# Filler matmuls around the first row loads and at the end of a fused attention and expert layer, with the last batch's experts reordered

## What was changed

Thirty filler matmuls go to TensorE's list ahead of its first wait for the row loads, and two half-height ones behind most of the first scores. In the last body the last values product comes first; the experts of batch 6 begin earlier, go to the D ring and are spread over body slots 8 to 24. The last batch's experts come in a new order over both rings, and VectorE sums them in one loop after all else.

```diff
 PV_PHASE = 3
-WARM_FIRST, WARM_LAST = 40, 10
+WARM_FIRST, WARM_LAST, WARM_COPY = 40, 10, 2
+WARM_LOADS, WARM_MAXIMA, WARM_SLOTS = 30, 2, 5
 GATE_STEPS = 17
...
-FIRST_BODY = {"xn_t": 42, "q": 45, "k": 48}
-LAST_BODY = {"e1a": 1, "e1b": 1, "e2a": 2, "e2b": 2, "e3a": 17, "e3b": 17}
-LAST_BATCH = {"e1b": "e2a", "e2a": "e3a", "e2b": "e1b", "e3a": "e2b"}
+FIRST_BODY = {"xn_t": 42, "q": 45, "k": 48, "rows0": 53}
+SOON = {"e0a": 51, "e0b": 51, "e1a": 57, "e1b": 57}
+LAST_BODY = {"e2a": 8, "e2b": 10, "e3a": 22, "e3b": 24}
+LAST_BATCH = ("e1a", "e2a", "e3a", "e0a", "e0b", "e1b", "e2b", "e3b")
+EARLY_BIASES = ("e0a", "e0b", "e1a")
+BIAS_BESIDE = {"e2a": "e1b", "e3a": "e2b"}
+LAST_AT = 35
...
               "split0", "mix3", "mix0")
+POOL_LATE = ("split1", "x_bias", "mix1", "split2", "norm2", "split3", "mix2", "mix3", "mix0", "late1")
+POOL_LAST = ("x_bias", "late2", "norm2", "late3", "mix0")
 POOL_FIRST = ("split0", "qsplit", "ksplit")
...
-    def slot_of(body, slot, name):
-        return {-1: FIRST_BODY, B: LAST_BODY}.get(body, {}).get(name, slot)
+    def place_of(slot, name, b, lag):
+        if b == B - 1 and name[0] == "e":
+            return B, LAST_AT + LAST_BATCH.index(name)
+        if b == B - 2 and name in SOON:
+            return B - 1, SOON[name]
+        if b == B - 2 and name in LAST_BODY:
+            return B, LAST_BODY[name]
+        return b - lag, FIRST_BODY.get(name, slot) if b - lag == -1 else slot
+    placed = [(place_of(slot, name, b, lag), name, b) for slot, name, lag, _ in TASKS for b in range(B)]
...
-        return [(LAST_BATCH.get(name, name) if body + lag == B - 1 else name, body + lag)
-                for slot, name, lag, _ in TASKS if slot_of(body, slot, name) == s and 0 <= body + lag < B]
+        return [(name, b) for place, name, b in placed if place == (body, s)]
+    def summed_last(name, b):
+        return b == B - 1 and name[0] == "e" and name[1] != "0"
...
-        def ring_of(name, b):
+        def ring_of(name, b, body):
             if b == B - 1 and name[0] == "e":
-                return "A" if name[1] == "0" else "D"
-            if b == B - 2 and name == "e3a":
-                return "A"
+                return "A" if name in ("e0a", "e0b", "e2b", "e3b") else "D"
+            if body >= B - 1 and name[0] == "e":
+                return "D"
             return next(ring for _, other, _, ring in TASKS if other == name)
...
                 for name, b in tasks_at(body, s):
-                    place = a_place if ring_of(name, b) == "A" else d_place
+                    place = a_place if ring_of(name, b, body) == "A" else d_place
                     place[name, b] = len(place)
...
                 pool.wait_ge(gate, GATE_STEPS * (b + 1))
-                raw = slice(4 if (f"e{t}a", b) in d_at else 0, NE)
-                pool.tensor_tensor(prod[:, t % 2, raw, :], prod[:, t % 2, raw, :],
-                                   combine_w[:, b % 2, t, raw].unsqueeze(2).to_broadcast([P, raw.stop - raw.start, P]),
-                                   ALU.mult).then_inc(mixed, 1)
-                pool.wait_ge(mixed, n + 1)
+                if (f"e{t}b", b) in a_at:
+                    raw = slice(4 if (f"e{t}a", b) in d_at else 0, NE)
+                    four = [P, raw.stop - raw.start, P]
+                    pool.tensor_tensor(prod[:, t % 2, raw, :], prod[:, t % 2, raw, :],
+                                       combine_w[:, b % 2, t, raw].unsqueeze(2).to_broadcast(four),
+                                       ALU.mult).then_inc(mixed, 1)
+                    pool.wait_ge(mixed, n + 1)
+                    steps = 1
+                else:
+                    steps = 2
                 pool.tensor_tensor(sum4[:, :, :], prod[:, t % 2, 0:4, :], prod[:, t % 2, 4:8, :], ALU.add)\
-                    .then_inc(mixed, 1)
+                    .then_inc(mixed, steps)
                 pool.wait_ge(mixed, n + 2)
...
             for body in BODIES[1:]:
-                for name in POOL_FIRST if body == -1 else POOL_ORDER:
+                for name in {-1: POOL_FIRST, B - 1: POOL_LATE, B: POOL_LAST}.get(body, POOL_ORDER):
                     if name == "biases" and body == 0:
...
                     b = body - 1 if name == "mix0" else body - 2
-                    if name == "mix0" and 0 <= b < B or name in ("mix1", "mix2", "mix3") and 0 <= b < B - 1:
+                    if name == "mix0" and 0 <= b < B or name in ("mix1", "mix2", "mix3") and 0 <= b < B - 2:
                         mix(b, int(name[-1]))
+                    if name.startswith("late"):
+                        mix(B - 2, int(name[-1]))
...
                     for name, b in tasks_at(body, s):
-                        if (name, b) in a_at:
+                        if (name, b) in a_at and not summed_last(name, b):
                             take_task(b, name)
...
-            def last_sums(half):
+            def last_sums():
                 b = B - 1
-                for e in range(4 * half, 4 * half + 4):
+                dve.wait_ge(y_free, 16 * b)
+                dve.wait_ge(gate, GATE_STEPS * B)
+                for e in range(NE):
                     for t in range(1, QT):
-                        at = d_at[f"e{t}{'ab'[half]}", b]
-                        bank = d_bank[at % ND]
-                        if e % 4 == 0:
-                            dve.wait_ge(d_filled, at + 1)
-                            if half:
-                                d_taken(dve, f"e{t}a", b)
-                        else:
-                            dve.wait_ge(last_mixed[t], 3 * half + e % 4)
-                        step = V.scalar_tensor_tensor(
-                            out=y[:, t, :], in0=bank[:, P * (e % 4):P * (e % 4) + P], scalar=combine_w[:, b % 2, t, e:e + 1],
-                            in1=y[:, t, :] if e else x1[:, b % 2, t, :], op0=ALU.mult, op1=ALU.add)
-                        step.then_inc(last_mixed[t] if e % 4 < 3 else d_done, 1)
+                        name = f"e{t}{'ab'[e // 4]}"
+                        if e % 4 == 0 and (name, b) in a_at:
+                            a_made(dve, name, b)
+                        elif e % 4 == 0:
+                            d_made(dve, name, b)
+                        if e > 0:
+                            dve.wait_ge(last_mixed[t], e)
+                        V.scalar_tensor_tensor(
+                            out=y[:, t, :], in0=e_tile(name, b)[:, P * (e % 4):P * (e % 4) + P],
+                            scalar=combine_w[:, b % 2, t, e:e + 1],
+                            in1=y[:, t, :] if e else x1[:, b % 2, t, :], op0=ALU.mult, op1=ALU.add)\
+                            .then_inc(last_mixed[t], 1)
...
                                             ALU.subtract).then_inc(dve_centred, 1)
+                        if s == VAR2_AT + 1 and b == B - 1:
                             dve.wait_ge(dve_centred, 2)
...
                     for name, b in tasks_at(body, s):
-                        if b == B - 1 and name in ("e3a", "e3b"):
-                            if name == "e3a":
-                                dve.wait_ge(y_free, 16 * b)
-                                dve.wait_ge(gate, GATE_STEPS * B)
-                            last_sums("ab".index(name[2]))
-                        elif (name, b) in d_at and not (b == B - 1 and name[0] == "e"):
+                        if (name, b) in d_at and not summed_last(name, b):
                             take_task(b, name)
...
                             gate_step(b, s - GATE_AT)
+            last_sums()
...
-            def keep_warm(moving, n):
+            def keep_warm(moving, n, bank=a_bank[0]):
                 for _ in range(n):
-                    T_.matmul(a_bank[0][:, 0:moving.shape[-1]], identity_bf[:, :], moving, start=True, stop=True)
+                    T_.matmul(bank[:, 0:moving.shape[-1]], identity_bf[:, :], moving, start=True, stop=True)
...
                 strip, pair, queries = strip_of(idx)
+                if u == 0:
+                    keep_warm(warm_tile[:, :], WARM_LOADS, pv_bank)
                 if idx == 0:
...
+            def fill_half():
+                for _ in range(WARM_MAXIMA):
+                    T_.matmul(pv_bank[:, 0:3 * P], identity_bf[0:64, :], warm_tile[0:64, 0:3 * P], start=True, stop=True)
...
+            biased = set()
...
                 T_.matmul(bank[:, :], ones3[rows, :], eb_rows[rows, :], start=True, stop=False)
+                biased.add((name, b))
...
                 if name[0] == "e":
-                    paired = b < B - 1
-                    if not paired:
+                    if (name, b) not in biased:
                         expert_biases(b, name)
-                    elif name[2] == "a":
-                        expert_biases(b, name)
+                    if b < B - 2 and name[2] == "a":
                         expert_biases(b, name[:2] + "b")
+                    if b == B - 1 and name in BIAS_BESIDE:
+                        expert_biases(b, BIAS_BESIDE[name])
```

(15 more changed lines are left out.)

## What the kernel has to compute

```python
# x: [8, 512, 128] f32; 16 heads of 8; 8 true experts and 2 null ones, top 2
x = x + attention(layernorm(x))          # q, k, v, o with scales and biases, softmax over 512 keys
h = layernorm(x)
gate_probs = softmax(h @ gate_w.T + gate_b)            # 10 per token
weights, selected = top_k(gate_probs, 2)
combine_w = normalised weights of the selected true experts   # 8 per token
expert_out = einsum('td,edh->teh', h, expert_w) + expert_b
x = x + einsum('te,teh->th', combine_w, expert_out)
```

## The kernel as it stood

| Engine | Busy us | Share |
|---|---|---|
| TensorE (PE) | 457.8 | 92% |
| VectorE (DVE) | 428.4 | 86% |
| ScalarE (ACT) | 336.1 | 67% |
| GpSimd (POOL) | 277.0 | 55% |

### One profiled run, no edit

The page is one execution under the profiler, slowest core; times in us unless marked ns, Lnnn a source line. Parts: engine busy times, 40 slices in busy tenths (PEclk is TensorE's granted clock), DMA queues, the critical chain, the costliest instruction groups (busy, mean ns, idle before and its releaser), DMA issues.

```text
span 500.0 us, 8457 instructions
## 1 busy us (share of the span) xinstructions
PE 457.8 (92%) x2802; PEld 143.8 (29%) x2802; DVE 428.4 (86%) x914; ACT 336.1 (67%) x643; POOL 277.0 (55%) x418
## 2 busy tenths in 40 slices
PE   5489998899999999999999999999999999999795
PEld 4121322322233322332233222332233223222331
DVE  7889889999999899989999999989899998930365
ACT  3026888787778767776778677777777677777220
POOL 7748271345464666647674666547543374336473
PEclk9675999999999999999999999999999999999879
DMA  8301100200021002200120002200220000000000
GB/s 259 125 21 53 60 1 24 91 24 3 13 86 40 3 10 83 67 1 3 52 85 22 3 24 70 67 2 1 71 85 3 3 23 3 3 2 22 1 16 26
DMA packets 19497, 19.38 MB, mean 39 GB/s; under 512 B 3831, under 2 KB 17021, under 8 KB 19454
## 3 DMA queue, kind: packets, MB, share of 16 engines
q1 hardware_dynamic: 18654, 18.19, 11.0%
q10 hardware_dynamic: 800, 0.66, 0.4%
HBM read 3.23 MB, written 2.10 MB: 11 GB/s over the span
## 4 chain that ended last, share of the span: by engine, by line
PE 73%; DVE 14%; ACT 10%; issue 2%; POOL 0%; DMA 0%; DVEq 0%; POOLq 0%; ACTq 0%
PE pv_bank L864 22%; PE a_bank L840 15%; DVE neg_max L641 9%; PE d_bank L851 7%; PE d_bank L940 7%; ACT probs L575 7%; PE a_bank L940 6%; PE a_bank L907 3%; PE d_bank L882 2%; ACT xn_t L538 2%; PE d_bank L936 2%; PE d_bank L927 1%; PE d_bank L911 1%; PE a_bank L827 1%; PE d_bank L917 1%
## 5 line engine op out<-in xcount | busy, mean ns | idle before, releaser
L641 DVE TENSOR_REDUCE neg_max<-d_bank 128x1 f32<-128x512 f32 x512 | 324.7, 680 | 24.9 <-PE d_bank L851 24.4
L575 ACT ACTIVATE probs<-a_bank 128x512 f32<-128x512 f32 x512 | 275.7, 597 | 69.9 <-PE a_bank L840 68.9
L851 PE MATMUL d_bank<-k_rows,q_rows 64*128 64x512 bf16 x512 | 165.7, 395 | 11.3 <-DMA k_rows<-qk_parts 7.8
L840 PE MATMUL a_bank<-q_rows,k_rows 64*128 64x512 bf16 x512 | 160.3, 387 | 12.6 <-ACT probs L575 7.9
L864 PE MATMUL pv_bank<-probs,v_ones 128*32 128x512 f32 x1024 | 137.3, 608 | 0.5 <-ACT ctx_raw L534 0.5
L840 PEld LDWEIGHTS a_bank<-q_rows,k_rows 64*128 64x128 bf16 x512 | 34.6, 94 | 167.5 <-ACT probs L575 121.8
L449 POOL TENSOR_TENSOR prod<-prod,combine_w 128x512 f32<-128x512 f32 (+1 forms) x29 | 31.9, 1100 | 73.3 <-DVE prod L679 70.9
L538 ACT COPY prod<-a_bank 128x512 f32<-128x512 f32 x31 | 18.2, 586 | 39.7 <-PE a_bank L940 39.7
L423 POOL TENSOR_TENSOR max_parts<-neg_max,zeros 128x16 bf16<-128x16 f32 x32 | 7.1, 222 | 66.8 <-DVE neg_max L641 66.7
L851 PEld LDWEIGHTS d_bank<-k_rows,q_rows 64*128 64x128 bf16 x512 | 34.3, 94 | 32.7 <-DVE neg_max L641 23.0
L940 PE MATMUL d_bank<-w_exp,xn_t 128*128 128x512 f32 x66 | 38.6, 669 | 0.0
(11 more groups left out here) (117 smaller groups left out, 477.0 us busy)
## 6 DMA issues: line engine op xcount, KB each, us to landing
q_rows<-qk_parts SPq DMA_DIRECT2D x96, 64.0 KB, 2.1
k_rows<-qk_parts SPq DMA_DIRECT2D x86, 64.0 KB, 2.1
x_all<-x SPq DMA_DIRECT2D x8, 256.0 KB, 6.3
layer_out<-y SPq DMA_DIRECT2D x8, 256.0 KB, 2.0
k_rows<-qk_parts ACTq DMA_DIRECT2D x10, 64.0 KB, 2.1
w_exp<-experts SPq DMA_DIRECT2D x1, 512.0 KB
q_rows<-max_rows SPq DMA_DIRECT2D x32, 16.0 KB
q_rows<-zero_rows SPq DMA_DIRECT2D x6, 64.0 KB
```

Of the source, the lines that this page charges most:

```text
L575: act.activation(probs[:, a % NPROBS, :], a_tile("st", a)[:, :], ACT.Exp).then_inc(a_done, 1)
L641: V.reduce_max(neg_max[:, n % 2, t, c:c + 1], d_tile("s", u)[:, :], AX_X, negate=True)\
L840: T_.matmul(a_tile("st", a)[:, :], k_rows[b % 2][strip, pair, keys], q_rows[b % 2][strip, pair, :], start=True, stop=True).then_inc(a_fill ...
L851: T_.matmul(d_tile("s", u)[:, :], q_rows[b % 2][strip, pair, queries], k_rows[b % 2][strip, pair, :], start=True, stop=True).then_inc(d_fi ...
```

## A guess before measuring

TensorE was taken to pace the middle, left alone; gains at both ends (start 2, last slots 3, gate 2, sums 3.5) sum to 10.5 us, less 1 for contention and half clock, giving 491.0 us, range 487.5 to 495.5.

## Timing with the edit

Change in run time: -1.7%.

The changed kernel takes 492.19 us (median of 4, 491.9 to 492.66) against 500.96 us of the kernel before, measured beside it: a ratio of 0.9826 with a 95% interval of 0.9805 to 0.9846. That is 8.8 us faster. The prediction said 491.0 us with 487.5 to 495.5, so the time lies in the range.

The account below looks back on a forecast made before the run.

Parts of the forecast that it names:

- The gate, forecast 2 us shorter: Last gate on VectorE, 7.7 us: batch 6 reaches GpSimd already multiplied and earlier, which should shorten it by about 2 us.
- The sums, forecast 3.5 us shorter: After the gate: expert tiles no longer wait for sums to free banks; 24 sums follow in 6.5 us, not 10.
- a risk: At the end: 1 us taken off the gain for contention and for experts that may still run at half clock.
- The start, forecast about 2 us: Row loads and first scores: thirty fillers keep the clock up, VectorE's 1.06 and 0.49 us waits shrink; about 2 us.
- a danger: First scores: if the clock falls, 27 half-height pairs make TensorE slower than VectorE by nearly 0.5 us each.
- The last slots, forecast about 3 us: Before the last values product: of 4.5 us of batch 6's experts, half enters earlier slots that absorb some; about 3 us.
- e0: A pair of batch 6's expert products on TensorE, ahead of the last values product; the prediction gives it no separate size.
- e1: A pair of batch 6's expert products on TensorE, 1.05 us each, in slot 57, ahead of the last values product.
- The e2 pair behind the product: Experts moved into gaps behind the last values product: transposes delayed some 0.7 us, about what a higher clock saves in projection.
- The strongest way to slower: Fillers fail to hold the clock, thirty take 13 us, half-height pairs slow TensorE; about 510 us; chance of slower 0.05.

## Afterwards

### Why the prediction was right, and the terms that were mis-sized

**Main cause.** The kernel became 8.8 us faster (500.96 to 492.19 us) mainly at the end: from the last gate's logits to the last sum VectorE took 17.7 us before (479.79 to 497.52) and 11.2 after (476.35 to 487.54), 6.5 of the 9.9 us between the two profiled spans: 2.95 in the gate, because GpSimd's long products no longer run beside it, and 3.6 in the sums, because they no longer wait for tiles and for a store. The start gave 2.4 us. Each cause was undone alone on the changed kernel: GpSimd products put beside the gate again cost 2.3 us (494.47 us), the end fillers left out 2.6 us (494.82), the last experts' banks tied to the sums again 1.7 us (493.85), the start fillers left out 2.0 us (494.19). These are not exact shares, as each was undone with the others in place.

**The gate, forecast 2 us shorter: right mechanism, a little more.** It went from 7.69 to 4.74 us, 2.95 less. Before, two small steps with two SBUF inputs (1.59 and 1.31 us) ended with the GpSimd product they ran beside; with such products put back behind batch 6, two steps of 0.20 us took 1.82 and 0.96 us and the gate 7.13 us. A rest of it is left in the changed kernel: two steps take 0.51 and 0.50 us beside the end of batch 6's mix.

**The sums, forecast 3.5 us shorter: right size, half of it for the reason given.** The step was that the expert tiles no longer wait for sums to free banks. From the weights to the last sum it is 6.45 us in place of 10.04, as the 24 sums of 0.27 us said. VectorE's timeline of the kernel before shows four waits in that stage, 3.47 us together (in brackets):

```profile
488.19 0.61 DVE L696 SCALAR_TENSOR_TENSOR y<-d_bank,combine_w,x 128x128 f32<-128x128 f32 x2 [0.71 <-DMA layer_out<-y]
489.77 0.35 DVE L696 SCALAR_TENSOR_TENSOR y<-d_bank,combine_w,x 128x128 f32<-128x128 f32 x1 [0.98 <-PE d_bank L940]
...
493.47 0.35 DVE L696 SCALAR_TENSOR_TENSOR y<-d_bank,combine_w,y 128x128 f32<-128x128 f32 x1 [0.76 <-PE d_bank L940]
494.85 2.67 DVE L696 SCALAR_TENSOR_TENSOR y<-d_bank,combine_w,y 128x128 f32<-128x128 f32 x10 [1.02 <-PE d_bank L940]
```

The last two, 1.78 us, are the waits for banks: with e2b and e3b tied to the sums again, just these two came back (0.76 and 1.02 us), and so spreading the eight tiles over both rings is needed. The 0.98 us is the wait for the third tile, late after two tiles of 2.00 us each at a granted clock of 0.60 and 0.72 (480 to 490 us); in the changed kernel the clock is 1.00 there. So the full clock is needed as well, which the sum treated as a risk and took 1 us off for: without the twelve end fillers it fell to 0.50 from 475 to 480 us, and the sums waited 0.74, 0.50 and 1.02 us for tiles. The 0.71 us is the wait for the store of batch 6's output, because the sums write into the same tile. It is gone because GpSimd is through with batch 6 at 478.33 us in place of 486.13; the prediction did not name it, and no run puts it back alone.

**The start, forecast about 2 us: right size, but the filler it counted on is not enough.** The prediction let the thirty fillers during the row loads keep the clock up. Alone they did not: the clock was 1.00 until 20 us, then 0.72 and 0.60, 1.00 again from 30 to 35 us and 0.58 from 35 to 40, and the kernel took 494.10 us, against 494.19 with no start fillers. With both kinds of filler it is 1.00 throughout. The half-height pairs behind the first scores, which the prediction priced only as a danger, are needed to keep 1.00; whether they would do it without the thirty was not run. Their danger (TensorE slower than VectorE by 0.5 us at each pair if the clock fell) did not come about: VectorE took 35 maxima in 21.02 us with no wait.

**The last slots, forecast about 3 us: the term that failed.** The step was that half of batch 6's experts would go into slots where TensorE, busy 8.93 of 10 us, "can absorb some". The stage gave 1.57 us, 0.45 of it before its last 20 us, from a source that stays open. TensorE's idle moments there are its own wait for ScalarE (four waits, 1.3 us from 440 to 462 us before the change), through a ring of three banks; while TensorE works at an expert pair, ScalarE runs dry and waits. The timeline of ScalarE after the change, behind such a pair (in brackets its idle time before):

```profile
452.86 2.06 ACT L605 ACTIVATE probs<-a_bank 128x512 f32<-128x512 f32 x4 [3.08 <-PE a_bank L869]
```

With 1.26 us of expert products cut out of those slots, the last product began 1.36 us earlier and the kernel took 490.75 us: the slots had absorbed nothing of them. A pair also became dearer, since its two biases no longer run side by side: in the chain the e0 and e1 pairs take 2.75 and 2.65 us against 2.13 and 2.23 before. With the 2.24 us of the e2 pair, which went behind the product, that comes to 1.20 us less, and 1.12 were measured in those last 20 us. The e2 pair behind the product was indeed hidden, as forecast: from the product's end to the projection's end it is 5.46 us, with 2.7 us of expert tiles in it, against 5.50; part of the room came from the projection, which fell from 1.72 to 0.89 us in the chain.

**What was missed between projection and logits.** This took 0.5 us more. GpSimd's power for the second norm now stands behind its last mix of tile 2: its input was there at 470.53 us, and it began at 471.92. Before, it followed within 0.14 us. The ten end fillers end at the same moment as the norm (473.77 and 473.73 us), so both hold the transposes; without the fillers TensorE still waited 2.38 us for the norm. No run moves the mix alone.

The terms too small (gate and start, by 1.3 us together) and the term too large (the slots, by 1.4 us) nearly cancelled, and that 491.0 us came so close to 492.19 is in part luck. The strongest way to slower, 510 us through fillers at half clock, did not occur.

### What to carry to other kernels

Idle time of an engine that waits for its partner through a short ring can be latency: work put there was paid in full here, 1.36 us for 1.26 us, while the gaps in a chain of dependent steps, together with a shorter projection, hid a whole expert pair. When a stage has several waits, read each one's releaser before giving the whole gain to one cause; the sums had three. If the clock matters, fill not only the one long wait but also the thin stretch behind it, and read the granted clock stretch by stretch. Before moving work to GpSimd, ask which VectorE steps with two SBUF inputs will run beside it.

### What the runs showed of the hardware that was not expected

The granted clock fell to 0.72 and 0.60 after the row loads although TensorE had been busy 6.42 of 7.5 us at 1.00 right before and 3.88 of 5 us in the stretch itself; with the half-height pairs behind most scores it stayed at 1.00. A VectorE step of 0.20 us beside GpSimd products did not slow down in proportion: it ended within 0.1 us of the product's end (1.82 us beside a product of 1.90 us, 0.96 beside one of 1.26).
